# Splitting the router's logit products into four groups, and moving two low parts ahead of a weighting

**Trace summary.** The page is one execution under the profiler, slowest core; times in us unless marked ns, Lnnn a source line. Parts: engine busy times, 40 slices in busy tenths (PEclk is TensorE's granted clock), DMA queues, the critical chain, the costliest instruction groups (busy, mean ns, idle before and its releaser), DMA issues.

```text
span 230.6 us, 3525 instructions
## 1 busy us (share of the span) xinstructions
PE 193.5 (84%) x1056; PEld 159.4 (69%) x1056; DVE 187.9 (81%) x470; ACT 85.0 (37%) x156; POOL 129.2 (56%) x153
## 2 busy tenths in 40 slices
PE   0097766494979899979999899979999699999995
PEld 0074445374758578968988579969887597988885
DVE  5899999999869999995778999988879896625531
ACT  2180703040224376620244373802143617246510
POOL 6886887697564689533533888623637550306200
PEclk9999999957599999995999999998999999999999
DMA  6999020020001100000132000000100000020001
GB/s 229 396 353 325 21 68 0 3 70 0 0 0 28 42 4 0 3 0 0 47 111 71 0 0 0 0 0 23 46 23 3 0 0 4 23 68 3 0 23 68
DMA packets 9964, 11.84 MB, mean 51 GB/s; under 512 B 1120, under 2 KB 8416, under 8 KB 9952
## 3 DMA queue, kind: packets, MB, share of 16 engines
q1 hardware_dynamic: 9424, 11.16, 14.5%
q10 hardware_dynamic: 528, 0.52, 0.7%
HBM read 9.59 MB, written 2.10 MB: 51 GB/s over the span
## 4 chain that ended last, share of the span: by engine, by line
DVE 44%; PE 37%; issue 9%; POOL 4%; ACT 2%; DMA 2%; DVEq 1%; ACTq 0%
DVE z L648 10%; DVE z L631 6%; PE m_ps L272 5%; PE m_ps L273 5%; DVE st L601 5%; PE m_ps L274 5%; PE y_ps L297 5%; DVE z L638 5%; DVE hl L760 3%; DVE hw L754 3%; PE y_ps L298 2%; DVE xl L779 2%; DVE x_sb L668 2%; PE ob_ps L328 2%; DMA x_sb<-x 2%
## 5 line engine op out<-in xcount | busy, mean ns | idle before, releaser
L297 PE MATMUL y_ps<-kv,toep 128*128 128x320 f32 x128 | 52.8, 497 | 9.8 <-DVE z L638 8.9
L648 DVE TENSOR_TENSOR z<-z 128x512 f32<-128x512 f32 x64 | 49.8, 783 | 0.1
L906 POOL TENSOR_TENSOR kv<-kx 128x640 f32<-128x640 f32 x32 | 41.4, 1297 | 0.0
L913 POOL TENSOR_TENSOR z<-z 128x128 f32<-128x128 f32 x32 | 19.9, 620 | 38.3 <-DVE z L648 38.3
L298 PEld LDWEIGHTS y_ps<-kv,toep 128*128 128x128 f32 x128 | 27.2, 213 | 12.5 <-issue 3.9
L631 DVE TENSOR_TENSOR z<-y_ps,qx 128x320 f32<-128x320 f32 x64 | 30.8, 482 | 5.8 <-PE y_ps L298 5.7
L297 PEld LDWEIGHTS y_ps<-kv,toep 128*128 128x128 f32 x128 | 22.9, 210 | 15.8 <-DVE z L638 9.1
L754 DVE TENSOR_TENSOR hw<-hg,ob_ps 128x512 f32<-128x512 f32 x32 | 21.2, 681 | 12.4 <-PE ob_ps L328 10.5
L517 ACT ACTIVATE hg<-m_ps,b_sb 128x512 f32<-128x512 f32 x32 | 22.0, 698 | 25.2 <-PE m_ps L274 25.1
L523 ACT CAST hh<-hw 128x512 fp32r<-128x512 f32 x32 | 19.6, 628 | 30.4 <-DVE hw L754 30.4
L298 PE MATMUL y_ps<-kv,toep 128*128 128x160 f32 x128 | 30.7, 325 | 0.0
(11 more groups left out here) (120 smaller groups left out, 417.1 us busy)
## 6 DMA issues: line engine op xcount, KB each, us to landing
kx<-k SPq DMA_DIRECT2D x8, 384.0 KB, 3.2
toep<-ssm SPq DMA_DIRECT2D x4, 512.0 KB, 7.5
out<-x_sb SPq DMA_DIRECT2D x16, 128.0 KB, 1.7
x_sb<-x SPq DMA_DIRECT2D x1, 1024.0 KB, 11.7
hw<-w SPq DMA_DIRECT2D x2, 512.0 KB, 11.0
hg<-w SPq DMA_DIRECT2D x1, 1024.0 KB, 5.2
x_sb<-x ACTq DMA_DIRECT2D x1, 512.0 KB, 4.0
x_sb<-x SPq DMA_DIRECT2D x1, 512.0 KB, 6.4
```

The lines of the kernel that those rows point to most:

```text
L297: nc.tensor.matmul(yp[:, 0:2 * n], toep[:, h, 0:P], k, start=True, stop=False)
L648: nc.vector.tensor_tensor(zz[:, :, 0:n], zz[:, :, 0:n], zz[:, :, n:2 * n], ALU.add).then_inc((fold1, fold2)[k], 1)
L906: nc.gpsimd.tensor_tensor(dst, near, far, ALU.mult).then_inc(kv_ok, 1)
```

**Timings so far.**

| | us |
|---|---|
| median of 3 runs (lowest to highest) | 232.97 (231.91 to 233.64) |
| the profiled execution's own time | 232.3 |
| its span in the trace | 230.6 |
| TensorE matmul busy | 193.5 (84%) |
| VectorE busy | 187.9 (81%) |
| GpSimd busy | 129.2 (56%) |
| ScalarE busy | 85.0 (37%) |

**Task.**

```python
def reference(x, ctx, ssm_kernel, D, w_gate, W1, b1, W2, b2):
    # attention-like part: k = v = ctx, q = layernorm(x), 16 heads of 8 channels, L = 256
    kv = einsum('bhil,bhjl->bijhl', k_, v_)
    y = causal convolution of kv with ssm_kernel[h] along l      # by FFT in the reference
    out = einsum('bijhl,bhil->bjhl', y + kv * D[h], q_)
    x = x + out
    # experts, on layernorm(x), 2048 tokens of 256
    raw = softmax(xn @ w_gate)                # 8 logits per token
    topk_w, topk_idx = top_k(raw, 2); topk_w = softmax(topk_w)
    combine = sum(one_hot(topk_idx, 8) * topk_w[..., None], axis=1)
    for e in range(8):
        h = gelu(xn @ W1[e] + b1[e]); out += combine[:, e:e+1] * (h @ W2[e] + b2[e])
    return x + out
```

**Change tried.** On TensorE `logits` takes a range of tiles and signals after each tile, `convolve` takes a range of heads. In an iteration with a next group, the first logit tile stands between the two heads of the next convolution's fourth step, the second behind that step, the third and fourth each behind a tile of down products (in the first group of batches, where there are no down products, tiles 2 to 4 follow the step together). In the last iteration tile 1 stands ahead of the second down tile and tiles 2 to 4 behind it. The router waits for all four signals. On VectorE the low parts of experts 4 and 5 stand ahead of the weighting of expert 7, right behind the second norm's moments; before, they stood behind the next convolution's second step, with those of experts 6 and 7.

```diff
@@ -284,10 +284,10 @@
                         if b == GB - 1:
                             t.then_inc(xnT_ps, 1)
 
-            def convolve(g, s, first=False):
+            def convolve(g, s, first=False, heads=range(HS)):
 
                 pe.wait_ge(kv_ok, g * STEPS + s + 1)
-                for hh in range(HS):
+                for hh in heads:
                     h = s * HS + hh
                     if first and h % toep_rows == 0:
                         pe.wait_ge(toep_ok, h // toep_rows + 1)
@@ -375,10 +375,10 @@
                         if b == GB - 1:
                             t.then_inc(x2T_ps, 1)
 
-            def logits(g):
+            def logits(g, tiles):
 
                 pe.wait_ge(xl_ok, (g + 1) * NC)
-                for t in range(GB):
+                for t in tiles:
                     tok = slice(t * P, (t + 1) * P)
                     o = t * 2 * E
                     for c in range(NC):
@@ -387,7 +387,7 @@
                     for c in range(NC):
                         m = nc.tensor.matmul(tr_ps[1][:, o:o + E], xl[:, c, tok], wgr[:, c, 0],
                                              start=False, stop=c == NC - 1)
-                m.then_inc(logit_ps, 1)
+                    m.then_inc(logit_ps, 1)
 
             def iteration(t, prev, tail, nxt):
 
@@ -429,14 +429,22 @@
                     if not prev:
                         pe.wait_ge(high_ok, PARTS)
                         pe.wait_ge(low_ok, 1)
-                    logits(t)
-                if nxt:
-                    convolve(t + 1, 3, not tail)
-                if prev and not nxt:
-                    outputs(n, 1, range(LOW_POOL, E))
+                    if not nxt:
+                        logits(t, range(0, 1))
+                        outputs(n, 1, range(LOW_POOL, E))
+                        logits(t, range(1, GB))
+                if nxt:
+                    convolve(t + 1, 3, not tail, range(0, 1))
+                    if tail:
+                        logits(t, range(0, 1))
+                    convolve(t + 1, 3, not tail, range(1, HS))
+                    if tail:
+                        logits(t, range(1, 2) if prev else range(1, GB))
                 if prev:
                     for tile in range(1 if nxt else 2, GB):
                         outputs(n, tile, range(LOW_POOL, E))
+                        if nxt and tail and tile < GB - 1:
+                            logits(t, range(tile + 1, tile + 2))
                 if nxt:
                     convolve(t + 1, 4, not tail)
                 if tail:
@@ -690,7 +698,7 @@
 
                 step = stepper(n, 0)
                 lg = tr_ps[1][:, 0:GB * 2 * E].rearrange("p (t r e) -> p t e r", t=GB, r=2)
-                dve.wait_ge(logit_ps, n + 1)
+                dve.wait_ge(logit_ps, (n + 1) * GB)
                 step(nc.vector.reduce_sum(lg_sb[:], lg, AX))
                 step(nc.vector.reduce_max(lmax[:], lg_sb[:], AX))
                 done = step(nc.vector.tensor_tensor(lsub[:], lg_sb[:], wide(lmax[:]), ALU.subtract), wait=False)
@@ -813,11 +821,13 @@
                 if tail:
                     norm2(t)
                 if prev:
+                    low(n, 4)
+                    low(n, 5)
                     weigh(n, 7)
                 if nxt:
                     attend(t + 1, 1)
                 if prev:
-                    for e in range(LOW_POOL, E):
+                    for e in range(6, E):
                         low(n, e)
                 elif tail:
                     weight_low(wgr[:, :, 1], wg_sb[:], wgr[:, :, 0], 1)
```

**Forecast.** The prediction took TensorE's clock to bound the kernel where the change acts, with the router capping the gain. Its terms summed as 232.97 - 2.1 - 1.1 + 1.0 - 0.3 = 230.5 us, range 228.3 to 233.6.

**Effect.** Faster: a run takes 1.4% less time than it did.

| | us |
|---|---|
| before, median of 4 runs | 233.01 (231.91 to 233.64) |
| after, median of 4 runs | 229.16 (228.73 to 230.29) |
| ratio after to before | 0.9864, 95% interval 0.9825 to 0.9903 |
| span in the trace, before and after | 230.6 and 227.1 |

What follows compares the result with a forecast made beforehand.

Steps and rivals of the forecast that it cites:

- main step: Second and third group: breaking up the run of sixteen logit products keeps TensorE's clock up, worth 2.1 and 1.1 us.
- the forecast's prices for the clock: Logits to down tile: at full clock the work would be 3.4 us shorter in the second group, 1.4 in the third.
- The cap by the router: Second group: router's last write at 117.07 us, combine transposes at 119.20, so at most 2.1 of 3.4 us come off.
- A few tenths per middle group: VectorE, middle groups: two low parts leave a stretch where GpSimd is busy; 0.3 us in the sum.
- The later second norm: Two low parts ahead of the eighth weighting delay the second norm; nothing lost in middle groups, 1 us in the last.
- The slack that was to take up the later logits: Last group: logits end one down tile later, which the slack before combine_T takes up, so no cost.

**Why the prediction was right on the time and wrong on the cause.**

The forecast was 230.5 us, range 228.3 to 233.6, faster; measured 229.16. Its direction held and its size nearly. Its main step did not: that breaking up the run of logit products keeps TensorE's clock up, and that this is worth 2.1 and 1.1 us in the two middle groups.

**The main cause is the move of two low parts on VectorE, not the split of the logits.** With that move alone the kernel took 225.81 us, 3% less than before; with the split alone 235.76, 1.4% more. The change as made is the one, worth 6.5 us, less the other, 3.4 us. That the forecast came near is luck in the size: it gave the gain to the half that costs, and its two large errors, the move taken at a few tenths and the split's cost taken at nothing, were of opposite sign.

**How the move works.** VectorE's low part is a subtraction of two operands in SBUF. Four of them in a row took 4.07 us in the kernel before, while GpSimd's two folds and a pairs product ran; each held the other up (the pairs product took 1.70 us for its usual 1.25). Two of them made earlier, while GpSimd works on a 128x4 power, took 1.28 us, and the other two 1.54. With the fold beside them (1.12 us for 1.75), 1.9 us per middle group come off VectorE's list. That GpSimd is what lengthens the low parts was shown by a kernel that left VectorE's list alone and put one pairs product of GpSimd later: the four low parts took 3.01 us and the kernel 229.70 us. The Trainium skill, "SBUF — State Buffer", section "Who interferes with whom", states that a VectorE instruction with two SBUF inputs contends with a GpSimd instruction that reads SBUF, and that one with at most one, outside the two-port modes, does not; the traces agree: the multiplications by q out of PSUM kept their 0.48 us beside GpSimd's pairs product, and the folds and low parts did not keep theirs.

**What the move is worth, in its two parts.** One is the clock: in the kernel before it was at 0.50 for some 7 us in the second group and 3 in the third, with the low parts moved it stayed at 1.00 in both. With the logits in one run and the low parts late, the third stretch took 48.85 us with the fall and 47.18 without it, 1.7 us; the second took 50.80 with the longer fall, 3.6 more than that 47.18 (with the split, 51.80 with a fall of 7 us and 48.94 without, 2.9). So the forecast's prices for the clock, 1.4 and 3.4 us, were nearly right, and the wrong half of the change was credited with them. The other part is VectorE's time: at full clock a middle group took 47.18 us with late low parts and 45.95 with early ones, 1.2 us less, with the logits in one run; with the split in both, 48.94 and 46.82, 2.1 us less. The kernel with the later pairs product took 47.09 and 47.21 us for its middle groups, no less than that 47.18, so what it gained over the kernel before is the clock; whether its later pairs product cost what the shorter low parts gave, no run shows.

**What brings the clock down stays open.** The forecast said that the run of sixteen small products does, and that breaking it up is enough. That failed: with the products split but the low parts late, the clock fell to 0.50 from 105 to 110 us as before; with the products in one run but the low parts early, it stayed at 1.00 in both middle groups. The next candidate, TensorE's idle time ahead of the logits (1.04 us for the last low part, 0.46 us for `xl`), does not settle it. For it speak that the early low parts close both gaps and the clock stays up, and that filling them with idle products kept the clock up in the third group and halved its fall in the second. With GpSimd's pairs product later the larger gap alone was gone, 0.46 us stood ahead of the same run, and the clock stayed up in both. Against it speak three stretches: with the split alone, the third group had gaps of 1.04 and 1.12 us and no fall; with the gaps filled, the second group still fell; with the run put behind the fourth step and the low parts early, the clock fell in the third group behind that run, with 0.19 us of idle time ahead of it. So neither the run nor the idle time is enough by itself. The two middle groups of the kernel before have the same order and the same gaps, and their falls lasted 7 and 3 us, so something else than the order counts too.

**The cap by the router.** The forecast let at most 2.1 us of the clock's 3.4 come off in the second group, since the router's last write ended at 117.07 us before. The stretch lost 4.15 us. The cap was taken as fixed, and it moved, to 116.19 us: the rows' low part `xl` ended 1.0 us sooner in the trace although the first group was 1.2 us later, and with it the router. A bound read from the trace before holds only while nothing ahead of it gets faster.

**"A few tenths per middle group" for the low parts** was the term most mis-sized: it measured 1.2 to 2.1 us of VectorE's time, and the clock on top of it.

**The later second norm, 1 us in the last group** was about right. In the second group the norm's first row starts 2.4 us behind the end of the moments for 1.6 before. With the low parts' move alone the last stretch grew by 0.95 us, from 37.64 to 38.59. The slack that was to take up the later logits there did not quite: with the split as well it grew to 39.21, 0.6 more.

**The first group was left out of the forecast**, and cost 1.1 us: with its logits put back in one run ahead of the fourth step the kernel took 228.03 us for 229.16. In that group one fold holds VectorE for 4.21 us, beside GpSimd's 4.69 us subtraction on a weight. The whole run of logits used to be done by the time TensorE waited for that fold. TensorE and VectorE of the kernel after show what came of it, three logit tiles at the lower clock behind a long idle time, and a router that waits for them:

```profile
57.56 1.40 PE L297 MATMUL y_ps<-kv,toep 128*128 128x320 f32 x2 [3.40 <-DVE z L646]
...
59.10 0.63 PE L385 MATMUL tr_ps<-wgr,xh 128*128 128x16 f32 x2
...
61.89 0.23 DVE L702 TENSOR_REDUCE lg_sb<-tr_ps 128x32 f32<-128x64 f32 x1 [1.07 <-PE tr_ps L388]
```

**Why the split costs.** Between the kernel with the low parts' move alone and the kernel with both, the split costs 1.2 us in the first group, 0.7 and 0.9 in the middle groups (stretches of 45.97 and 45.95 us against 46.65 and 46.82) and 0.6 in the last. It puts the fourth convolution step ahead of most logits. That step waits for VectorE to free a bank, and the router waits for the last group of logits: its wait was 1.76 us in the second group of the kernel after, and nothing with the logits in one run and the low parts early. With the split the combine transposes waited for the router's last write in both middle groups (0.41 and 0.23 us), without it in neither.

**What to carry to other kernels.**

When a change has two parts, price each alone, and also what the cheap-looking one does to a shared resource: a row whose mean is half again its shortest (a low part of 1.0 us for 0.65) was time held up by another engine here, and was worth more than the row's place in the order suggested. Look at what GpSimd runs beside VectorE instructions with two SBUF operands, and place those beside GpSimd's small work, or those that read PSUM beside its large. Before blaming a run of small products for a clock fall, undo each suspect alone and look at every group: here neither the run nor the idle time ahead of it accounted for all falls. Do not move work out of a shadow in which it is free.

**What the runs showed of the hardware.**

Sixteen products of 8 and 16 columns, 1.7 us in one run behind an unbroken stretch of wide ones, left the granted clock at 1.00 in both middle groups of the kernel with only the low parts moved. Behind gaps of 1.04 and 0.46 us, in the kernel before, the clock fell to 1.2 GHz within the same run in one group, for about 7 us (0.50 from 103.3 to 110.1 us), and right behind it in the next, for about 3 us (154.5 to 157.9). Gaps of 1.04 and 1.13 us with no such run went with a fall in one group, and gaps of 1.04 and 1.12 us in the next group of the same kernel with none (1.00 from 154 to 160 us). A 128x4 power on GpSimd slowed from 1.02 to 1.39 us beside two low parts of VectorE, which kept their 0.68 us.
